# A windowed-attention stage with one ring of eight accumulator banks and transposed value products

### What does this kernel compute?

```python
# 16 heads of 64, windows of 32 tokens; keys of a window: its own 32 and the 32 before
q, k, v = split(shift_tokens(x) @ Wqkv)          # 128 -> 3 * 1024
q, k = rotary(l2norm(q) * qs), rotary(l2norm(k) * ks)
sim  = einsum('bhwie,bhwje->bhwij', q, look(k)) * 8.0     # masked: i < j or i > j + 32
out  = einsum('bhwij,bhwje->bhwie', softmax(sim), look(v))
x = out @ Wo + x                                  # 1024 -> 128
xn = layernorm(shift_tokens(x)) * g + b
a, gate = split(xn @ W1 + b1)                     # 128 -> 2 * 341
x = (a * gelu(gate)) @ W2 + b2 + x
```

### Which lines change?

- Values: `values` is one call a chunk. The window of v is now the stationary operand (64 keys x 64 features) and the transposed probabilities are the moving one (32 tokens), so results stand with features on the partitions. `turn_c` and `scale_c` are gone; `store_c` copies the result straight to SBUF, and the layout of `wo` follows.
- Softmax: `divide` multiplies the probabilities by the inverse sums before `turn_p`; `invert` is split by halves; the buffer of probabilities is doubled.
- PSUM: all eight banks form one ring. A table, `USES`, lists the 40 uses of one iteration in TensorE's order; use n takes bank n modulo 8 and waits for the reader of the use eight places before. `gl` has three buffers.
- The four bodies are ordered anew, with work from up to five pairs at once (`LAG` 4 becomes 6).
- Attention branch: of the first batch's four stacks only the first is loaded during the projections, the other three at the start of the attention block.
- In the layer loads `load_ffn` is issued ahead of `windows(first + 1, 1)`.

```diff
-                        for hg in range(GROUPS):
-                            for a in range(3):
-                                for j in range(3):
-                                    if FIRST_BACK + (9 * hg + 3 * a + j) * (N_TURNS - FIRST_BACK) // (9 * GROUPS) == n:
-                                        load_stack(sp, 0, hg, a, j)
+                        for part in range(9):
+                            if FIRST_BACK + part * (N_TURNS - FIRST_BACK) // 9 == n:
+                                load_stack(sp, 0, 0, part // 3, part % 3)
...
+            for hg in range(1, GROUPS):
+                for a in range(3):
+                    for j in range(3):
+                        load_stack(sp, 0, hg, a, j)
...
-        p = [sb(f"p{e}", [P, 8, WIN]) for e in range(2)]
+        p = [[sb(f"p{u}{e}", [P, 8, WIN]) for e in range(2)] for u in range(2)]
-        cx = [sb(f"cx{r}", [P, 512]) for r in range(2)]
...
-        px, pt, sc = banks("px", 2), banks("pt", 2), banks("sc", 2)
-        pw, pf = banks("pw", 1)[0], banks("pf", 1)[0]
+        ring = banks("ring", 8)
...
+        N_EARLY, N_WO, N_FFN = 16 * 7, 16 * 2, 16 * (1 + 3 * NF + 3)
+
+        LAG = 6
+
+
+        USES = (("sc", 0, 0, 3), ("sc", 1, 0, 3), ("out", 0, -1, 5), ("pt", 1, 1, 4), ("pt", 0, 1, 4), ("q", 1, 0, 2),
+                ("k", 1, 0, 2), ("ct", 0, 1, 4), ("ct", 1, 1, 4), ("v", 0, 1, 3), ("v", 1, 1, 3), ("kt", 1, 1, 3),
+                ("qt", 1, 1, 3), ("k", 0, 0, 2), ("wo", 0, 1, 4), ("qt", 0, 1, 3), ("v", 0, 0, 2), ("kt", 0, 1, 3),
+                ("q", 0, 1, 2), ("turn", 0, -1, 4), ("pt", 1, 0, 3), ("sc", 0, 1, 3), ("sc", 1, 1, 3), ("q", 1, 1, 2),
+                ("pt", 0, 0, 3), ("k", 1, 1, 2), ("v", 1, 0, 2), ("back", 0, -1, 4), ("ct", 0, 0, 3), ("ct", 1, 0, 3),
+                ("kt", 1, 0, 2), ("k", 0, 1, 2), ("hid", 0, -1, 4), ("hid", 1, -1, 4), ("qt", 1, 0, 2), ("qt", 0, 0, 2),
+                ("kt", 0, 0, 2), ("wo", 0, 0, 3), ("hid", 2, -1, 4), ("q", 0, 0, 1))
...
+        def bank_before(what, i, u, r):
+
+            at = place(what, i, u)
+            behind = USES[at][3]
+            for n in range(at - len(ring), at - (LAG + 1) * len(USES), -len(ring)):
+                w0, i0, u0, behind0 = USES[n % len(USES)]
+                r0 = r + (behind - behind0 + n // len(USES))
+                if not outside(r0):
+                    return READ[w0][i0], 2 * r0 + (u0 + 1) if u0 >= 0 else r0 + (1 + PAIRS) if w0 == "out" else r0 + 1
+            return None, 0
+
+        def bank_free(engine, what, i, u, r):
+
+            semaphore, value = bank_before(what, i, u, r)
+            wait(engine, semaphore, value)
...
-                chunk(pe, exped[e], r, u)
-                bank_free(pe, PT_USES, "pt", e, u, r)
-                bank = pt[bank_of(PT_USES, "pt", e, u)]
+                chunk(pe, divided[e], r, u)
+                bank_free(pe, "pt", e, u, r)
+                out = bank("pt", e, u)
-                    src = p[e][:, 2 * n:2 * n + 2, :].rearrange("p h k -> p (h k)")
-                    mm = nc.tensor.transpose(bank[:, n * P:(n + 1) * P], src, t.ident[:])
+                    src = p[u][e][:, 2 * n:2 * n + 2, :].rearrange("p h k -> p (h k)")
+                    mm = nc.tensor.transpose(out[:, n * P:(n + 1) * P], src, t.ident[:])
...
-            def values(r, u, e):
...
+            def values(r, u):
...
+                landed = 16 * WINDOW_DMAS * r + 16 * WINDOW_DMAS
+                hold(pe, landed, 2 * r + (u + 1), *[bank_before("ct", par, u, r)[1] for par in range(2)])
+                for par in range(2):
+                    chunk(pe, p_stored[par], r, u)
+                    wait(pe, v_windows[par][u], landed)
+                    bank_free(pe, "ct", par, u, r)
                 for n in range(4):
                     for w in range(4):
-                        for par in range(2):
-                            rows, keys = slice(BAND * w, BAND * (w + 1)), slice(HD * par, HD * (par + 1))
-                            at = 256 * e + HD * n
-                            mm = nc.tensor.matmul(sc[par][rows, at:at + HD], pts[e][keys, n, rows], vw[u][keys, w, at:at + HD],
-                                                  start=True, stop=True, skip_group_check=True)
-                mm.then_inc(valued[e], 1)
-
-            def turn_c(r, u, par):
-                if outside(r):
-                    return
-                chunk(pe, c_scaled[par], r, u)
-                bank_free(pe, PT_USES, "ct", par, u, r)
-                bank = pt[bank_of(PT_USES, "ct", par, u)]
-                for n in range(4):
-                    mm = nc.tensor.transpose(bank[:, n * P:(n + 1) * P], cx[par][:, n * P:(n + 1) * P], t.ident[:])
-                mm.then_inc(c_flipped[par], 1)
+                        for e in range(2):
+                            for par in range(2):
+                                keys, at = slice(HD * par, HD * (par + 1)), 256 * e + HD * n
+                                out = bank("ct", par, u)
+                                mm = nc.tensor.matmul(out[HD * e:HD * (e + 1), P * n + BAND * w:P * n + BAND * (w + 1)],
+                                                      vw[u][keys, w, at:at + HD], pts[e][keys, n, BAND * w:BAND * (w + 1)],
+                                                      start=True, stop=True)
+                mm.then_inc(valued, 1)
...
             def body(pair):
+                scores(pair - 3, 0)
+                ffn_out(pair - 5)
+                turn_p(pair - 4, 1, 1)
+                turn_p(pair - 4, 1, 0)
+                project(pair - 2, 0, "q", 1)
+                project(pair - 2, 0, "k", 1)
+                values(pair - 4, 1)
+                project(pair - 3, 1, "v", 0)
+                project(pair - 3, 1, "v", 1)
+                turn_k(pair - 3, 1, 1)
+                turn_q(pair - 3, 1, 1)
+                project(pair - 2, 0, "k", 0)
+                project_out(pair - 4, 1)
+                turn_q(pair - 3, 1, 0)
+                project(pair - 2, 0, "v", 0)
+                turn_k(pair - 3, 1, 0)
+                project(pair - 2, 1, "q", 0)
+                ffn_turn(pair - 4)
+                turn_p(pair - 3, 0, 1)
+                scores(pair - 3, 1)
+                project(pair - 2, 1, "q", 1)
+                turn_p(pair - 3, 0, 0)
+                project(pair - 2, 1, "k", 1)
+                project(pair - 2, 0, "v", 1)
+                ffn_back(pair - 4)
+                values(pair - 3, 0)
+                turn_k(pair - 2, 0, 1)
+                project(pair - 2, 1, "k", 0)
+                ffn_hidden(pair - 4, 0)
+                ffn_hidden(pair - 4, 1)
+                turn_q(pair - 2, 0, 1)
                 turn_q(pair - 2, 0, 0)
+                turn_k(pair - 2, 0, 0)
+                project_out(pair - 3, 0)
+                ffn_hidden(pair - 4, 2)
                 project(pair - 1, 0, "q", 0)
...
             def store_c(r, u, par):
                 if outside(r):
                     return
-                chunk(act, c_flipped[par], r, u)
+                chunk(act, valued, r, u, back=-VALUED_AHEAD)
                 chunk(act, out_projected, r, u, back=1)
-                nc.scalar.copy(ot[par][:], pt[bank_of(PT_USES, "ct", par, u)][:]).then_inc(c_stored[par], 1)
+                nc.scalar.copy(ot[par][:], bank("ct", par, u)[:]).then_inc(c_stored[par], 1)
...
-            def invert(r, u):
-                if outside(r):
-                    return
-                for e in range(2):
-                    chunk(dve, summed[e], r, u)
-                nc.vector.reciprocal(rinv[:], rs[:]).then_inc(inverted, 1)
-
-            def scale_c(r, u, par):
-                if outside(r):
-                    return
-                for e in range(2):
-                    chunk(dve, valued[e], r, u, back=-VALUED_AHEAD)
-                chunk(dve, inverted, r, u)
-                chunk(dve, c_flipped[par], r, u, back=1)
-                factor = rinv[:].rearrange("p (x s) -> p x s", s=2)[:, :, par]
-                nc.vector.tensor_tensor(by_head(cx[par][:]), by_head(sc[par][:]), per_head(factor), ALU.mult).then_inc(c_scaled[par], 1)
+            def invert(r, u, e):
+                if outside(r):
+                    return
+                chunk(dve, summed[e], r, u)
+                nc.vector.reciprocal(rinv[:, 8 * e:8 * e + 8], rs[:, 8 * e:8 * e + 8]).then_inc(inverted[e], 1)
+
+            def divide(r, u, e):
+                if outside(r):
+                    return
+                chunk(dve, inverted[e], r, u)
+                nc.vector.tensor_tensor(p[u][e][:], p[u][e][:], per_head(rinv[:, 8 * e:8 * e + 8]), ALU.mult).then_inc(divided[e], 1)
```

More of the change, by code:

```diff
@@ L771, in windowed @@
         xnf = sb("xnf", [P, 2 * P])
-        gl = sb("gl", [P, 2 * P])
+        gl = [sb(f"gl{n}", [P, 2 * P]) for n in range(NF)]
         hid = sb("hid", [P, NF, 2 * P])
@@ new lines, in windowed @@
+        LAG = 6
```

(146 more changed lines are left out.)

266 lines of the change are left out of this document (88 added, 178 removed).

### Where does the old version spend its time?

How to read it: one execution, slowest core, us unless ns; L and a number is a source line. 1 busy time by engine, 2 the same in 40 slices (tenths; PEclk the granted TensorE clock), 3 DMA queues, 4 the chain that set the end, 5 groups by cost and what they waited for, 6 DMA issues and landing times. The chain is left out here.

```text
span 4150.4 us, 175670 instructions
## 1 busy us (share of the span) xinstructions
PE 3851.7 (93%) x67089; PEld 2602.4 (63%) x67328; DVE 3192.4 (77%) x5934; ACT 2936.1 (71%) x5873; POOL 2900.8 (70%) x3927
## 2 busy tenths in 40 slices
PE   4688888699999999999999999999999999999997
PEld 2234333267776677777677776777777777777775
DVE  7666666278888888888888888888888888888885
ACT  4366556467777777777777777777777777777774
POOL 4111111378888888888888888888888888888884
PEclk7699899799999999999999999999999999999998
DMA  2222220222222322223222223222232222222221
GB/s 75 68 30 30 34 28 11 75 63 61 61 61 61 87 61 61 61 61 84 64 62 63 63 66 83 62 62 61 61 87 61 61 61 61 71 61 61 61 62 52
DMA packets 176302, 250.35 MB, mean 60 GB/s; under 512 B 46919, under 2 KB 65989, under 8 KB 175301
## 3 DMA queue, kind: packets, MB, share of 16 engines
q1 hardware_dynamic: 176196, 248.94, 24.3%
HBM read 39.08 MB, written 8.39 MB: 11 GB/s over the span
## 5 line engine op out<-in xcount | busy, mean ns | idle before, releaser
L1023 PE MATMUL w_px<-w_wqkv,w_xs 128*128 (+1 forms) x2304 | 1185.3, 604 | 80.3 <-ACT w_raw L1245 53.5
L1023 PEld LDWEIGHTS w_px<-w_wqkv,w_xs 128*128 128x128 f32 x2304 | 371.5, 191 | 248.5 <-issue 224.9
L1442 POOL TENSOR_TENSOR w_qr<-w_qr,w_qrot 128x512 f32<-128x512 f32 x384 | 488.9, 1273 | 35.1
L1435 POOL TENSOR_TENSOR w_qrot<-w_raw,w_tc 128x512 f32<-128x512 f32 x384 | 489.1, 1274 | 18.3 <-ACT w_raw L1245 17.9
L635 DVE TENSOR_REDUCE a_row_max<-a_ring 128x1 f32<-128x640 f32 (+6 forms) x352 | 353.8, 1028 | 192.2 <-PE a_ring L465 186.0
L1428 POOL TENSOR_TENSOR w_qr<-w_raw,w_tc 128x512 f32<-128x512 f32 x384 | 489.0, 1273 | 14.0 <-ACT w_raw L1245 6.8
L570 ACT ACTIVATE a_probs<-a_wide 128x512 f32<-128x512 f32 (+1 forms) x608 | 323.8, 573 | 193.1 <-PE a_wide L486 117.7
L605 POOL TENSOR_SCALAR_AFFINE_SELECT a_probs<-a_probs 128x512 f32<-128x512 f32 x128 | 81.2, 634 | 511.4 <-ACT a_probs L570 511.4
L1122 PEld LDWEIGHTS w_pw<-w_ot,w_wo 128*128 128x128 f32 x3072 | 366.5, 192 | 57.5 <-issue 47.3
L1458 POOL TENSOR_TENSOR w_kr<-w_kr,w_rn 128x512 f32<-128x512 f32 x384 | 392.5, 1043 | 13.7
L1450 POOL TENSOR_TENSOR w_qr<-w_qr,w_rn 128x512 f32<-128x512 f32 x384 | 396.5, 1043 | 7.5
(11 more groups left out here) (159 smaller groups left out, 8891.3 us busy)
## 6 DMA issues: line engine op xcount, KB each, us to landing
w_vw<-w_v SPq DMA_DIRECT2D x1152, 128.0 KB
w_vw<-w_v SPq DMA_DIRECT2D x768, 64.0 KB
a_q_stack<-q_parts SPq DMA_DIRECT2D x144, 64.0 KB
a_k_stack<-k_parts SPq DMA_DIRECT2D x144, 64.0 KB
w_wqkv<-in_L_ffn_Wqkv SPq DMA_DIRECT2D x6, 1536.0 KB
q_parts<-ap_parts SPq DMA_DIRECT2D x8, 384.0 KB, 6.2
k_parts<-ap_parts SPq DMA_DIRECT2D x8, 384.0 KB, 6.4
w_wo<-in_L_ffn_Wo SPq DMA_DIRECT2D x24, 128.0 KB, 2.8
```

Of the source, the lines that this page charges most:

```text
L1023: nc.tensor.matmul(px[bank_of(PX_USES, what, i, u)][:], xs[u][:], rhs, start=True, stop=True).then_inc(done, 1)
L1435: nc.gpsimd.tensor_tensor(halves(qrot[i][:]), swapped(raw[i][:]), split_table(u, Q_SIN), ALU.mult).then_inc(q_rotated[i], 1)
L1442: nc.gpsimd.tensor_tensor(qr[i][:], qr[i][:], qrot[i][:], ALU.add).then_inc(q_added[i], 1)
```

### How fast was the old version?

| | |
|---|---|
| median of 3 runs (lowest to highest) | 4139.26 us (4138.58 to 4143.34) |
| profiled execution: its own time / its span | 4152.15 us / 4150.4 us |
| PE matmul busy, of the span | 3851.7 us, 93% |
| PE weight loads (PEld) busy | 2602.4 us, 63% |
| DVE / ACT / POOL busy | 77% / 71% / 70% |
| HBM traffic over the span | 11 GB/s |

### What happened to the run time?

Change in run time: -3.8%.

| | before | after |
|---|---|---|
| median of runs | 4141.3 us | 3986.7 us |
| ratio, 95% interval | | 0.9623 (0.9609 to 0.9637) |
| profiled execution: its span | 4150.4 us | 3987.8 us |
| first matmul of the attention block | 129.2 us | 111.9 us |
| first projection of the layers | 796.7 us | 768.2 us |

What follows compares the result with a forecast made beforehand. The prediction took TensorE to bound the six layers and summed 4139 - 192 (transposes) - 27 (ring) + 77 (values) + 30 (fill and drain) - 5 (early stacks) = about 4022 us, range 3930 to 4150 us.

Steps and rivals of the forecast that it cites:

- TensorE bounds the layers: In the six layers TensorE is the limit, busy 587.83 of 600 us, ahead of POOL, DVE and ACT.
- The transposes are worth 192 us in full: Removing turn_c's eight transposes a chunk takes some 2.0 us a pair off TensorE, 96 x 2.0 = 192 us.
- The ring is worth half of the one visible wait, 27 us: Eight banks take away about half of each iteration's 0.56 us wait for a projection's bank, 27 of 54 us.
- The values cost 77 us more: Value matmuls load 64 weight columns and stream 32, on four tiles: 0.4 us more a chunk, 77 us.
- The rival: Weight loads pace the values, doubling their 1.51 us a chunk: +278 us, 4223 us; slower by over 0.2% had chance 0.18.
- Fill and drain cost 30 us: The layers' pipeline is over one iteration deeper; 30 us allowed at its fill and drain.
- The early stack is worth 5 us: The early stacks of the attention branch are worth perhaps 5 us.
- VectorE trades scale_c for divide one for one, and the shorter iteration can bear it: In the layers VectorE swaps scale_c for divide; with POOL it comes to some 89% of the shorter iteration, which is bearable.

### Why the prediction's time held, and which of its terms did not

The main cause of the measured gain is a shorter iteration of the six layers, 32.82 us instead of 34.25, 96 times or 137 us; attention stacks that are loaded later give 17 to 22 us more. The shorter iteration takes two things together: TensorE lost the eight transposes of each chunk's values, and the ring of eight banks with the new order let it run on without them. Neither explains the gain alone. With the transposes put back into the kernel after, and nothing else changed, it took 4101.4 us, so they are worth 115 us there. With six of eight taken out of the kernel before, its banks and order kept, only 43 us came. And with uses held back as in a ring of six banks, the kernel after took 4678.5 us.

The forecast was 4022 us, in a range of 3930 to 4150; 3986.7 us was measured. Term by term:

- *TensorE bounds the layers.* Nearly. Before, it was busy 587.8 of 600 us, and yet taking 12 x 0.11 = 1.3 us of transposes out of an iteration shortened it by 0.40 us only, with TensorE still shown busy 587.9 of 600. A second pace lay close under TensorE's, and "98% busy" did not show it: the end of a matmul is modelled, and part of a wait behind it counts as busy (in the kernel after the wait for `divide` is 0.56 us by the starts, and 0.28 us of it show as idle).
- *The transposes are worth 192 us in full.* This step was too high. Put back into the kernel after they take 1.74 us of TensorE an iteration, 167 us in all, and lengthen it by 1.18, 113 us in all: the other 0.56 us is a wait of TensorE for `divide` that is there without them and gone with them.
- *The ring is worth half of the one visible wait, 27 us.* This step was mis-sized most. The kernel after with the transposes put back still has an iteration 0.25 us shorter than before, although its values cost some 0.9 us more. So the ring and the new order bring about 0.25 + 0.9 = 1.15 us an iteration, 110 us. This is a remainder and no measurement of the ring: the transposes put back wait for nothing, so it counts the waits of turn_c too, which went with the chain through `scale_c`. The ring, the order and that chain were not separated; the ring of six shows that this order cannot do with a shallow one.
- *The values cost 77 us more.* Measured 1.61 to 2.07 us a chunk by busy time over 500 us (46.8 us for 29 chunks, 62.1 us for 30), 0.46 us, 192 x 0.46 = 88 us. The rival's mechanism, that the weight loads set the pace, fits: with 75% more columns streamed the kernel took 3988.6 us, no more. Its price, a doubling, did not come: a load of 64 columns lasts 135 ns where one of 32 lasted 105, 1.29 times as long, and the values became 1.29 times as long (2.07 / 1.61). Whether the loads paced the old values, and what the four tiles in place of eight add, was not tested. The Trainium skill, TensorE: Matmul & The Clock Gate, section LDWEIGHTS (loading the stationary operand), gives a load P / 1.2 ns for P columns, by which a load of 64 columns lasts an estimated 53 ns, 27 ns longer than one of 32. The traces agree on the step, 30 ns, and differ on the whole, 135 ns; the measured figure stands.
- *Fill and drain cost 30 us.* They cost about 3: what lies outside the 96 iterations went from 55 to 58 us.
- *The early stack is worth 5 us.* It is worth 17 to 22. With all four stacks loaded early again the kernel took 4008.2 us, 21.5 more, and the attention block began at 129.6 us instead of 111.9: the loads held up the stores of the parts, on the same queue (6 us from issue to landing instead of 3.5), and ScalarE waited for these stores in the projections for 18.6 us, where in the kernel after it waits for none. The remaining 11 us by which the layers began earlier in the one profile are not the change's: two kernels with the old loads began them at 782.0 and 783.9 us, where the profile before has 796.7.
- *VectorE trades scale_c for divide one for one, and the shorter iteration can bear it.* Not so: a mean of 684 ns became 830, and GpSimd was slowed too (below). By the traces this costs time: the one divide of an iteration that TensorE waits for lasts 1.25 us, as it starts within a product of GpSimd, where others last 0.64 to 0.69, and TensorE loses 0.56 us there, 54 us in all. With the transposes put back the same divide starts as that product ends and the wait is gone. With GpSimd relieved of 1.7 us an iteration the kernel took 3986.2 us, no less, but there the divide still met the product and lasted 1.26 us.

The largest two misses cancelled: -113 for the transposes and about -110 for the ring and the order, where the forecast had -192 and -27, nearly the same sum, so it was luck that this part of the forecast held. The stacks (-17 to -22 instead of -5) and the ends (+3 instead of +30), less the values (+88 instead of +77), make up the difference to the forecast. What an iteration would gain if the divide and GpSimd's product did not meet stays open: the 54 us are an estimate from the traces, and no run moved the one or the other alone.

### What carries over to other kernels?

An engine that is 98% busy is not yet the only bound: work taken from it comes back as waits unless the buffers and the order behind it have room, so a removal and a deeper ring are to be judged together, and each by putting one of them back. A ring of result buffers in the order of the producer needs a depth that covers the slowest reader; two places fewer cost 7.2 us, on top of an iteration of 32.8 us, here. Loads that are not needed yet should not share a queue with stores that hold the producer. To relieve a neighbour engine does not test whether it is in the way: what counts is which of its instructions runs at the moment of the critical one.

### What did the runs show of the hardware?

VectorE and GpSimd hold each other up in `divide`. It multiplies two operands in SBUF, while `scale_c`, 684 ns in the mean, read one from PSUM. Timeline after, DVE:

```profile
2020.01 1.28 DVE L1608 TENSOR_TENSOR w_p<-w_p,w_rinv 128x512 f32<-128x512 f32 x2
...
2034.69 1.25 DVE L1608 TENSOR_TENSOR w_p<-w_p,w_rinv 128x512 f32<-128x512 f32 x1
```

And GpSimd at the same times:

```profile
2020.04 2.38 POOL L1446 TENSOR_TENSOR w_qr<-w_qr,w_qrot 128x512 f32<-128x512 f32 x1
...
2034.10 1.28 POOL L1432 TENSOR_TENSOR w_qr<-w_raw,w_tc 128x512 f32<-128x512 f32 x1
2035.33 0.71 POOL L1470 TENSOR_TENSOR w_ssc<-w_over,w_tiny 128x32 f32<-128x32 f32 x1
```

At 2020 us two divides come first, 1.28 us, and GpSimd's sum takes 2.38 us instead of 1.27. At 2034.7 us GpSimd came first, and one divide takes 1.25 us instead of 0.67: it ends 0.56 us after GpSimd's instruction does. The next on GpSimd then takes 0.71 instead of 0.25 us. The Trainium skill, SBUF — State Buffer, section Who interferes with whom, says that a VectorE instruction with two SBUF inputs contends with a GpSimd instruction that reads SBUF, that the shared port pair is an exclusive lock, and that the order of issue decides who blocks; the trace agrees in both orders. GpSimd's work grew by 1.8 us an iteration, from 28.6 to 30.4 us over windows of 600 us of the layers.
